# Expert stage of a macaron layer: semaphores and a one-column addition in place of POOL's drains ahead of indirect transfers

### Which function is being tuned?

```python
def _L0_ffn_ref(hidden_states, W_router, W1, b1, Wo, bo, ln_gamma, ln_beta):
    x = hidden_states.reshape(-1, H)
    logits = x @ W_router
    expert_idx = jnp.argmax(logits, axis=-1)
    h = jnp.einsum('th,ehi->tei', x, W1) + b1
    h = jax.nn.gelu(h, approximate=False)
    onehot = jax.nn.one_hot(expert_idx, E, dtype=x.dtype)
    intermediate = jnp.einsum('te,tei->ti', onehot, h)
    y = intermediate @ Wo + bo + x
    y = _layer_norm(y, ln_gamma, ln_beta)
    return y.reshape(B, S, H)
x = L0_attn_x
x = x + 0.5 * _L0_ffn_ref(_layernorm(x, axis=-1), ...)
x = x + _L0_attn_ref(_layernorm(x, axis=-1), ...)
x = x + 0.5 * _L0_ffn_ref(_layernorm(x, axis=-1), ...)
return x
```

### What was edited?

In `gather` and in `scatter` the index copy now raises a semaphore, POOL waits for it, and a one-column addition into a tile that nothing reads stands between that wait and the indirect transfer. The two drains are gone.

```diff
         gi = two("gather_index", [P, 1], U32)
+        paused = a("paused", [P, 2])
...
-                 "ht_ps ht_high_made ht_made y_ps z_made z_aggr z_var z_rstd zg_made out_made")
+                 "ht_ps ht_high_made ht_made y_ps z_made z_aggr z_var z_rstd zg_made out_made "
+                 "gather_at scatter_at")
...
                 def gather(j, p):
 
-                    g.tensor_copy(gi[p][:], index[:, ds(j)])
-                    pool.drain()
+                    g.tensor_copy(gi[p][:], index[:, ds(j)]).then_inc(s["gather_at"], 1)
+                    pool.wait_ge(s["gather_at"], j + 1)
+                    g.tensor_tensor(paused[:, 0:1], sh.lane[:, 0:1], sh.lane[:, 0:1], ALU.add)
                     g.indirect_dma_start(out=x[p], out_offset=None, in_=src,
...
                     pool.wait_ge(s["out_made"], j + 1)
-                    g.tensor_copy(si[p][:], index[:, ds(j)])
-                    pool.drain()
+                    g.tensor_copy(si[p][:], index[:, ds(j)]).then_inc(s["scatter_at"], 1)
+                    pool.wait_ge(s["scatter_at"], j + 1)
+                    g.tensor_tensor(paused[:, 1:2], sh.lane[:, 0:1], sh.lane[:, 0:1], ALU.add)
                     g.indirect_dma_start(out=dst, out_offset=bass.IndirectOffsetOnAxis(ap=si[p][:, 0:1], axis=0),
```

### What does the profiler show before the change?

One profiled execution on the slowest core, in us unless ns is written; L12 is line 12 of the kernel. 1 busy time (PEld: TensorE's weight loads), 2 busy tenths in 40 slices (PEclk: granted clock), 3 DMA queues, 4 the chain that ended last, 5 costly groups with the idle time before them and its releaser, 6 DMA issues. The chain is left out here.

```text
span 1268.4 us, 23622 instructions
## 1 busy us (share of the span) xinstructions
PE 1022.8 (81%) x7348; PEld 807.1 (64%) x7349; DVE 898.6 (71%) x2037; ACT 406.5 (32%) x748; POOL 617.4 (49%) x762
## 2 busy tenths in 40 slices
PE   5815988888995689999999999987305988888896
PEld 4814877777774256675766757566204877777776
DVE  5592788888885447878759687763293788888886
ACT  1211333333331145253443526432130323333332
POOL 3163566666664604617244260620273466666664
PEclk9999999999998689999999999986655999999998
DMA  6600000010000010011010100101060000110000
GB/s 238 197 0 18 23 31 31 32 32 32 32 26 29 17 34 17 5 48 34 18 33 17 50 17 17 34 1 34 17 245 16 19 32 31 33 33 30 27 31 18
DMA packets 35484, 51.66 MB, mean 41 GB/s; under 512 B 7260, under 2 KB 28252, under 8 KB 35424
## 3 DMA queue, kind: packets, MB, share of 16 engines
q1 hardware_dynamic: 28704, 34.10, 8.1%
q0 software_dynamic: 6720, 16.79, 4.1%
HBM read 39.07 MB, written 13.37 MB: 41 GB/s over the span
## 5 line engine op out<-in xcount | busy, mean ns | idle before, releaser
L767 ACT ACTIVATE stage<-stage 128x512 f32<-128x512 f32 x140 | 86.3, 633 | 343.1 <-DVE stage L631 343.1
L695 PE MATMUL ps_y<-wo_high,hidden_t_high 128*128 128x256 f32 x560 | 163.3, 292 | 2.1 <-DVE hidden_t_low L618 2.1
L695 PE MATMUL ps_y<-wo_high,hidden_t_low 128*128 128x256 f32 x560 | 157.7, 282 | 0.0
L695 PE MATMUL ps_y<-wo_low,hidden_t_high 128*128 128x256 f32 x560 | 157.5, 281 | 0.0
L695 PE MATMUL ps_h<-w_high,xn_t_high 128*128 x280 | 119.3, 426 | 34.8 <-DVE xn_t_low L608 34.2
L1130 POOL TENSOR_TENSOR y_rstd<-y_var,minus_half 128x16 f32<-128x16 f32 x8 | 23.7, 2959 | 197.0 <-DVE y_var L1266 197.0
L1113 POOL TENSOR_TENSOR x_mixed<-x_mixed,xn_t 128x512 f32<-128x512 f32 x80 | 97.1, 1250 | 42.5 <-DVE x_mixed L1230 42.5
L695 PE MATMUL ps_h<-w_low,xn_t_high 128*128 x280 | 112.3, 401 | 0.0
L695 PE MATMUL ps_h<-w_high,xn_t_low 128*128 x280 | 112.2, 401 | 0.0
L695 PEld LDWEIGHTS ps_y<-wo_high,hidden_t_high 128*128 128x128 f32 x560 | 105.5, 188 | 2.6 <-issue 2.6
L695 PEld LDWEIGHTS ps_y<-wo_low,hidden_t_high 128*128 128x128 f32 x560 | 105.7, 189 | 0.1
(11 more groups left out here) (203 smaller groups left out, 2453.7 us busy)
## 6 DMA issues: line engine op xcount, KB each, us to landing
stage<-in_L_ffn_W SPq DMA_DIRECT2D x8, 1024.0 KB, 9.6
x_in<-in_L_attn_x SPq DMA_DIRECT2D x8, 512.0 KB, 4.3
b<-in_L_ffn_b SPq DMA_DIRECT2D x8, 512.0 KB, 9.8
x_in<-after_ffn SPq DMA_DIRECT2D x8, 512.0 KB, 3.8
x_out<-after_ffn SPq DMA_DIRECT2D x8, 512.0 KB, 3.8
after_attention<-x_out SPq DMA_DIRECT2D x8, 512.0 KB, 3.0
stage<-in_L_ffn_Wo SPq DMA_DIRECT2D x2, 1024.0 KB, 15.0
stage<-in_L_attn_x,gather_index POOLq DMA_INDIRECT x35, 2.9
```

The lines of the kernel that those rows point to most:

```text
L695: m = mm.matmul(out_, lhs, rhs, start=first and n == 0, stop=last and n == 3 * len(pairs) - 1)
L767: nc.scalar.activation(hg[p][:, n * HB:(n + 1) * HB], hb[p][:, n * HB:(n + 1) * HB], ACT.Gelu).then_inc(s["h_made"], 1)
```

### How long did it take before?

| | |
|---|---|
| time, median of 3 runs | 1269.11 us (1262.69 to 1271.02) |
| profiled execution, its own time | 1270.16 us |
| its span | 1268.4 us |
| PE busy | 1022.8 us (81%) |
| DVE (VectorE) busy | 898.6 us (71%) |
| POOL (GpSimd) busy | 617.4 us (49%) |
| ACT (ScalarE) busy | 406.5 us (32%) |
| granted TensorE clock, mean | 0.93 |

### What did the forecast say?

The prediction took POOL to set the expert stage's pace until its gaps shrink, after which a tile wins only what other engines lose to it: 70 tiles x 0.4 = 28 us, 1269 - 28 = 1241 us, range 1220 to 1268.

### Did it help?

New time over old: 0.9597, so faster.

The kernel after the change takes 1215.62 us (median of 4 runs, 1213.97 to 1216.33) against 1266.05 us before, timed beside it (1262.69 to 1271.02). The ratio is 0.9597 with a 95% interval of 0.9556 to 0.9638: 50 us faster, where 28 were forecast, and under the low end of the range.

What follows compares the result with a forecast made beforehand.

Steps and rivals of the forecast that it cites:

- Step 1: Expert stage: POOL sets the pace, 8.13 us a tile, waited for VectorE's variance only 3 times, and the others wait for it.
- Step 2: Ahead of gather and scatter: gaps of 0.87 and 1.94 us fall to about 0.4 us each, POOL's round to about 6.1.
- the doubt: Ahead of the indirect transfers: part of the gap may belong to the transfer's own start and stay, so 0.4 us a tile.
- Step 3: Ahead of the scatter and the stage's second gather: longer gaps, 1.94 and 2.38 us, as the drain awaits the earlier transfer's work.
- Step 4: Expert-stage tile: wins about 0.4 us, from the 0.50 us a tile that TensorE's hidden products stood idle.
- Step 5: Expert stage, POOL no longer the limit: gain bounded by others' losses, about 0.5 us on TensorE, at most 0.78 on VectorE.

### Why was the prediction wrong?

The forecast was 1241 us, 28 us faster, with a range of 1220 to 1268; the kernel took 1215.62 against 1266.05, 50 us faster. The direction and the mechanism held; one term, what a tile can win once POOL is no longer the limit, was about half of what it should have been.

**The main cause.** In the expert stage POOL was the engine without slack. A tile took 8.13 us, and in 2.8 us of it POOL stood in front of its two indirect transfers, 0.87 us ahead of the gather and 1.94 us ahead of the scatter. With the drains gone these gaps are 0.42 and 0.44 us and the mean tile takes 7.25 us where it took 8.08: 59.5 us over the 70 tiles, of which the two drains that close the stages took 11.3 us back. That it is the time for which POOL is held was shown by bringing it back without any drain: nine one-column additions a tile, 0.15 us each, took the kernel from 1215.6 to 1251.1 us and the round to 7.6 us, and VectorE waited for POOL's rstd again. Four such additions a tile, which fit into POOL's waits, took it to 1219.9 us only and left the rounds as they were.

**Step 1, POOL sets the pace and waits for nobody: right.** Before, it waited for z's variance 3 times between 170 us and the end of the stage; after, 29 times, 20.6 us.

**Step 2, the gaps fall to about 0.4 us and POOL's round to about 6.1 us: right.** The copy's end to the transfer is 0.42 and 0.44 us. In a tile of 7.17 us POOL waits 0.57 + 0.51 us for VectorE, so its own round is 6.1 us. Nothing more of the gaps stayed, so the doubt for which the forecast took 0.4 us instead of 0.5 us a tile was not borne out.

**Step 3, the drain is longer where an indirect transfer has just run: the traces agree.** With the scatter's drain kept alone its gap stayed at 1.86 and 2.03 us; with the gather's kept alone, where the gather starts 3.6 us behind the scatter's end, its gap was 0.97 us. The two drains were therefore worth different sums. Taking away the scatter's alone gave a ratio of 0.9561, no less than both (0.9597); taking away the gather's alone gave 0.9816.

**Step 4, the tile wins about 0.4 us, since TensorE lost only 0.5 us to POOL: wrong, it won 0.83 us.** That is the mean of the steady rounds; by the stages, with their starts and ends, it is 59.5 / 70 = 0.85 us, and 0.96 us in the round shown here. The 0.5 us was one group of TensorE's idle time, the hidden products', averaged over all 70 tiles. TensorE waited in two places: ahead of the hidden products, 15.0 us in 25 tiles between 170 and 390 us, and ahead of the transposes, for the normalised x, 7.0 us in 26 tiles. That is 0.60 + 0.27 = 0.87 us a tile. Measured by starts in one round, the way from the hidden transposes to the hidden products shrank from 1.69 to 1.16 us, and that from the last hidden product to the next tile's transposes from 0.66 to 0.23 us: 0.96 us together. These are TensorE's rows of two rounds of the kernel before (start us, us, operation, [idle before <- releaser]):

```profile
255.01 0.40 PE L695 MATMUL ps_h<-w_high,xn_t_low 128*128 x1
255.67 0.44 PE L704 MATMUL ps_xt<-ident,stage 128*128 128x128 f32 x2 [0.27 <-DVE stage L601]
...
258.79 1.04 PE L725 MATMUL ps_ht<-ident,stage 128*128 128x128 f32 x8
260.48 0.50 PE L695 MATMUL ps_h<-w_high,xn_t_high 128*128 x1 [0.66 <-DVE xn_t_low L608]
```

And the same places after the change:

```profile
255.21 0.40 PE L699 MATMUL ps_h<-w_high,xn_t_low 128*128 x1
255.44 0.38 PE L708 MATMUL ps_xt<-ident,stage 128*128 128x128 f32 x2
...
258.54 1.03 PE L729 MATMUL ps_ht<-ident,stage 128*128 128x128 f32 x8
259.70 0.49 PE L699 MATMUL ps_h<-w_high,xn_t_high 128*128 x1
```

Both waits were VectorE's doing, and VectorE's own wait for POOL was the one to read: 54.8 us in 70 tiles, 0.78 us a tile on average and 23.7 us in 27 tiles, 0.88 us, in the steady rounds. The prediction had the 0.78 us, priced it at 1214 us, and set it aside for the smaller one of TensorE. That 1214 comes within 2 us of the 1215.62 is partly luck: 70 x 0.78 = 55 us stands for the 59.5 us won in the stages, and neither the closing drains nor the part of VectorE's work told of below is in it.

**Step 5, what TensorE loses bounds the gain, and not VectorE's wait: wrong, VectorE is at the limit now.** With one more VectorE instruction a tile, which adds 0.33 us to its row, the mean round rose from 7.25 to 7.59 us and the time by 0.0185 of the time before, 23 us. The whole instruction shows, as on an engine without slack, and TensorE, which had waited 2.1 us for VectorE ahead of the hidden products in the stretch from 170 to 390 us, waited 12.1 us from 170 to 380 us. After the change TensorE itself waited only 3.2 us between 170 and 380 us, and no run made its work longer, so that it stands at nearly the same limit is not excluded. VectorE's largest idle time between 170 and 390 us after the change, the load for the attention aside, is this small (waits of VectorE, in total, times, longest):

```profile
DVE stats L595 <- issue: 4.3, 11, 0.7
```

**A part that was not forecast: one VectorE operation became shorter.** In the steady rounds the last operation of a tile, a scalar_tensor_tensor over 128x256, took 750 ns before and 527 ns after, and POOL's two sums 827 and 899 ns before, 731 and 770 ns after. These are the two rows, first before, then after, between 160 and 380 us:

```profile
L651 DVE SCALAR_TENSOR_TENSOR stage<-stage,z_rstd 128x256 f32<-128x256 f32 x28 | 21.0, 750 | 3.4
```

```profile
L655 DVE SCALAR_TENSOR_TENSOR stage<-stage,z_rstd 128x256 f32<-128x256 f32 x31 | 16.3, 527 | 4.5 <-POOL z_rstd L540 0.9
```

Before, that VectorE operation ran beside POOL's sum (251.13 beside 250.76 to 251.57); after, it runs beside a one-column copy and addition (251.55 beside 251.12 to 251.76). In the kernel that holds POOL with nine additions it stands beside POOL's sum again (250.70 beside 250.37 to 251.18) and took 736 ns. The scalar_tensor_tensor ahead of it stayed as long as it was, 854 and 868 ns. That fits the overlap as the reason, which no run tested by itself. The Trainium skill, "SBUF — State Buffer", section "Who interferes with whom", says that a VectorE instruction with two SBUF inputs contends with a GpSimd instruction that reads SBUF. The traces agree that such a pair costs time, but the cost falls differently: before, both sides were longer where the last operation met a sum (0.74 and 0.81 us); after, the first scalar_tensor_tensor meets a sum (250.42 beside 250.43) and takes 1.02 us, while the sum takes 0.73 us. With all operations of VectorE's row, its work is about 0.2 us a tile shorter, its wait of 0.88 us for POOL is gone, and its other idle time is about 0.25 us longer: 0.83 us in all.

**A part that was given back: 11 us.** The drain that closes each expert stage takes 5.78 us after the change and 0.12 us before. The stages themselves became 59.5 us shorter and 2 x 5.66 us came back. That time is a debt of the whole stage and not a matter of the last transfers: a drain put a few us ahead of the last two scatters took 6.42 us, 0.8 of them beside POOL's own last operation, and left 0.22 us for the closing one. Keeping the drain ahead of the gather, where POOL has slack after the change, left 0.63 us and took 1208.97 us against 1264.52.

### What carries over to other kernels?

When an engine without slack is relieved, price the gain by the wait for it of the engine that comes next, in a steady round (0.88 us here, for 0.83 us won), and not by one idle group found downstream: TensorE's waits were spread over two groups, 0.60 and 0.27 us, and both closed together. A drain cost most where an indirect transfer had just been issued (1.94 against 0.87 us), so the one that stands closest behind a transfer is the one to take away; one that stands far behind and on an engine with slack can stay and may even pay (1208.97 us against 1264.52 with it kept, where the intervals overlap with those of both gone). And work that a drain used to take up in passing may be asked for at the next drain: look at the end of the block too.

### What did the runs show of the hardware?

POOL's drain took longer the more indirect transfers had run since the last drain. The closing drain took 0.12 us with 1 transfer behind the last drain (kernel before), 0.22 us with 2 (a drain added just ahead of the last two scatters), 0.63 us with 7, one gather and six scatters (only the gather's drain kept), and 5.78 us with 70 (both gone): 0.08 to 0.10 us for each further one. The drain added ahead of the last two scatters had 68 behind it and took 5.6 us from the end of POOL's instruction before it. In the loop this growth is small beside what the gap takes anyway: 0.93 and 0.86 us ahead of the first gather of each stage, with no transfer yet in the stage, 0.87 us with one and 0.97 us with two. The 5.78 us were the same to 6 ns in the full change, with four and with nine additions a tile and with one more VectorE instruction. These kernels' mean rounds go from 7.2 to 7.6 us and their POOL instructions differ by up to nine a tile, so neither the time nor the number of POOL's instructions since the last drain sets it. What is done in that time the profile doesn't show, and it stays open.

A drain that follows a transfer closely takes more than that: 1.94 us ahead of the scatter, where the gather's instruction ended 0.8 us before the drain could start, against 0.87 us ahead of the gather in the kernel before. A semaphore raised by the index copy and a one-column addition behind it took 0.42 us ahead of the gather and 0.44 us ahead of the scatter.

The same attention code took 551.3 to 559.4 us in eight profiled executions, with TensorE busy 451.6 us at a mean granted clock of 0.88 in the shortest and 459.4 us at 0.87 in one of the longest.
